# A sparse-attention layer whose projected query rows are laid out in another way and at another time

### What does this kernel compute?

```python
qr = _rmsnorm(hidden_states @ q_a_w.T, q_a_ln_w)            # 192 wide
q = (qr @ q_b_w.T).reshape(b, s, H, NOPE + ROPE)            # 16 heads, 128 + 64
q_nope, q_pe = (q[..., :NOPE], q[..., NOPE:])
q_pe = _rope(q_pe, cos, sin)
c_kv, k_pe = (ckv[..., :KVR], ckv[..., KVR:])               # 64 + 64, the same for all heads
k_pe = _rope(k_pe[:, :, None, :], cos, sin)
kv = (_rmsnorm(c_kv, kv_a_ln_w) @ kv_b_w.T).reshape(b, s, H, NOPE + VDIM)
k_nope, v = (kv[..., :NOPE], kv[..., NOPE:])
...
idx_scores = jnp.einsum('bqh,bhqk->bqk', iw, jax.nn.relu(jnp.einsum('bqhd,bkd->bhqk', iq, ik)))
_, top_idx = jax.lax.top_k(idx_scores, TOPK)                # TOPK = 64
...
allowed = keep & causal[None]
scores = jnp.einsum('bqhd,bkhd->bhqk', qh, kh) * SCALE
scores = jnp.where(allowed[:, None], scores, NEG)
attn = jax.nn.softmax(scores, -1)
out = jnp.einsum('bhqk,bkhd->bqhd', attn, v).reshape(b, s, H * VDIM)
return out @ o_w.T
```

### Which lines change?

The 64 latent rows of two heads are now projected together, 128 rows in one, for all eight pairs, into eight buffers of their own (`qlat`), during and right after the last index scores, while VectorE picks the 64 best; their copies out of PSUM are ScalarE's, the splits of their weights GpSimd's. In the attention steps only the turning rows are projected, those of both heads of a pair together: a projection (and its work on VectorE and GpSimd) in every second step. Of the first pair's queries two halves and not four pass through VectorE ahead of the picking. A head's score is no longer one product over 128 rows but the sum of two over 64 rows, one of the turning and one of the latent part; the two heads use the two halves of TensorE's rows, and a copy of the keys with its halves swapped (`kct2`, four transfers) serves both. The order is by columns first (128, then 256), in each the turning parts of both heads, their latent parts, then their bias products; both heads' scores are announced after the last of them. ScalarE's three passes over the third ternary weight move into the steps of the second to fourth pair, and the weights' scales are read after picking rounds 1, 5 and 8, not 1, 4 and 7. The tables of the rotary part hold no rows of ones and zeros any more.

```diff
-            def attention_weights(i):
-                for x in range(2):
-
-                    sp.wait_ge(q_wlo, i * 2 + (H - 1 + x))
-                    src = a["wq1"][i * 2 + x] if isinstance(i, int) else a["wq1"][bass.ds(i * 2 + x, 1), :, :, :].rearrange("a p k n -> (a p) k n")
-                    sp.dma_start(wi[x][:, :, KVR:P], src).then_inc(in_q[x], 16)
-
-            attention_weights(0)
+            def rotary_weights(p):
+
+                sp.wait_ge(q_wlo, H - 1 + p if p < 2 else rot_at(p - 2) + 1)
+                sp.dma_start(wi[p % 2][:, :, :], a["wq1"][p]).then_inc(in_q[p % 2], 16)
+
+            for p in range(3):
+                rotary_weights(p)
...
+            def rope_a(p, w):
+
+                gp.wait_ge(q_front, QF + 4 * p + 2 * w + 2)
                 ch.step(gp.tensor_tensor(ish[w][:, :], ish[w][:, :], tabs2[:, :], ALU.mult))
-                gp.wait_ge(q_scores, 4 * PAIRS)
-                gp.tensor_tensor(iqa[0][h][:, w * HALF:(w + 1) * HALF], ish[w][:, :], it1[w][:, :], ALU.add).then_inc(q_ready, 1)
+                if p > 1:
+                    gp.wait_ge(a_scores, 8 * (p - 1))
+                else:
+                    gp.wait_ge(q_scores, 4 * PAIRS + 4 * p)
+                gp.tensor_tensor(qrot[p % 2][:, w * HALF:(w + 1) * HALF], ish[w][:, :], it1[w][:, :], ALU.add).then_inc(q_ready, 1)
+
+            def split_lat(p):
+
+                x = (p + 1) % 2
+                whole = wabs[:, :, p * P:(p + 1) * P]
+                gp.wait_ge(q_chunk, 2 * (H + p))
+                ch.step(gp.tensor_copy(wihi[x][:, :, :], whole))
+                gp.tensor_tensor(wilo[x][:, :, :], whole, wihi[x][:, :, :].bitcast(F32), ALU.subtract).then_inc(q_wlo, 1)
+
+            def split_rot(p):
+
+                x = p % 2
+                gp.wait_ge(q_whi, H + 1 + p)
+                gp.tensor_tensor(wilo[x][:, :, :], wi[x][:, :, :], wihi[x][:, :, :].bitcast(F32), ALU.subtract).then_inc(q_wlo, 1)
+
+            def up_ternary(k):
+                gp.wait_ge(j_clip, 2 * k + 2)
+                gp.tensor_scalar(wt[k][:, :], uround[:, :], -1.0, 1.0, ALU.mult, ALU.add).then_inc(j_tern, 1)
...
+            split_rot(0)
+            rope_i(PAIRS - 1, 1, 1)
+            split_lat(0)
             gp.wait_ge(in_i2, 32)
-            for h in range(2):
-                for w in range(2):
-                    rope_first(h, w)
-            split_q(H + 2, 0)
-            split_q(H + 3, 1)
-
-            for k in range(3):
-                gp.wait_ge(j_clip, 2 * k + 2)
-                gp.tensor_scalar(wt[k][:, :], uround[:, :], -1.0, 1.0, ALU.mult, ALU.add).then_inc(j_tern, 1)
-            def rope_a(p, h, w):
-
-                q = q_index(p, h, w)
-                gp.wait_ge(q_front, 2 * q + 2 - QF)
-                ch.step(gp.tensor_tensor(ish[q % 2][:, :], ish[q % 2][:, :], tabs2[:, :], ALU.mult))
-                if p > 1:
-                    gp.wait_ge(a_scores, 8 * (p - 1))
-                else:
-                    gp.wait_ge(q_scores, 4 * PAIRS + 4)
-                gp.tensor_tensor(iqa[p % 2][h][:, w * HALF:(w + 1) * HALF], ish[q % 2][:, :], it1[q % 2][:, :], ALU.add).then_inc(q_ready, 1)
+            split_lat(1)
+            rope_a(0, 0)
+            split_lat(2)
+            rope_a(0, 1)
+            for p in range(3, PAIRS):
+                split_lat(p)
+            up_ternary(0)
+            split_rot(1)
+            up_ternary(1)
 
             for p in range(PAIRS):
                 for s in range(4):
-                    if p < PAIRS - 1:
-                        rope_a(p + 1, s % 2, s // 2)
-                    if s >= 2 and p < PAIRS - 2:
-                        split_q(H + 2 * (p + 2) + s - 2, s - 2)
+                    if p < PAIRS - 1 and s % 2 == 0:
+                        rope_a(p + 1, s // 2)
+                    if s == 3 and p < PAIRS - 2:
+                        split_rot(p + 2)
+                    if p == 4 and s == 1:
+                        up_ternary(2)
...
-            act.sem_inc(q_abs, 1)
-
-            def stage_q(m, x):
-
-                act.wait_ge(in_q[x], (m - x) * 8 + 16 + 8 * H)
-                act.wait_ge(q_wlo, m + (H - 1))
-                act.activation(wi[x][:, :, 0:KVR], pick_k(wabs, m), ACT.Copy).then_inc(q_abs, 1)
-                act.wait_ge(q_abs, m + 2)
-                split_q(m + H, x)
-
-            def pick_k(t, m):
-                return t[:, :, bass.ds(m * KVR, KVR)] if not isinstance(m, int) else t[:, :, m * KVR:(m + 1) * KVR]
+            def split_rot(p):
+
+                act.wait_ge(in_q[p % 2], 8 * H + 16 * (p // 2) + 16)
+                act.wait_ge(q_chunk, 2 * rot_at(p) - 2)
+                act.activation(wihi[p % 2][:, :, :], wi[p % 2][:, :, :], ACT.Copy).then_inc(q_whi, 1)
+
+            def lat_copy(p, w):
+
+                act.wait_ge(q_chunk, 2 * lat_at_(p) + w + 1)
+                if p >= PAIRS - 2:
+                    act.wait_ge(q_scores, 4 * PAIRS + 4)
+                act.activation(qlat[p][:, w * HALF:(w + 1) * HALF], chunk_bank[w][:, :], ACT.Copy, scale=QS1).then_inc(q_plain, 1)
...
-                    stage_q(0, 0)
+                    split_rot(0)
                 if s >= 2:
                     plain_copy(PAIRS - 1, 1, s - 2)
-            stage_q(1, 1)
             for s in range(4):
                 relus(PAIRS - 1, s)
+                if s >= 2:
+                    lat_copy(0, s - 2)
             weight_abs(0)
-            for k in range(3):
-                if k:
-                    weight_abs(k)
-                weight_round(k)
-                if k == 0:
-                    stage_q(2, 0)
-                    stage_q(3, 1)
+            lat_copies(1)
+            weight_round(0)
+            lat_copies(2)
+            weight_clip(0, 0)
+            lat_copies(3)
+            weight_clip(0, 1)
+            lat_copies(4)
+            weight_abs(1)
+            lat_copies(5)
+            lat_copies(6)
+            weight_round(1)
+            lat_copies(7)
+            weight_clip(1, 0)
+            weight_clip(1, 1)
+            weight_abs(2)
+            split_rot(1)
...
-                        stage_q(2 * (p + 2) + s - 2, s - 2)
+                    if s == 2 and p < PAIRS - 2:
+                        split_rot(p + 2)
+                    if s == 1 and p == 1:
+                        weight_round(2)
+                    if s == 1 and p in (2, 3):
+                        weight_clip(2, p - 2)
...
-                    front_first(0, s)
+                    front_a(0, s)
                 accumulate(PAIRS - 1, s)
-            for w in range(2):
-                front_first(1, w)
...
-                if r % 3 == 0:
-
-                    k = r // 3
+                if r in SCALE_AFTER:
+
+                    k = SCALE_AFTER.index(r)
...
-                        front_a(p + 1, s % 2, s // 2)
+                    if p < PAIRS - 1 and s % 2 == 0:
+                        front_a(p + 1, s // 2)
...
+            def project_lat(p):
+
+                pe.wait_ge(q_wlo, lat_at_(p) + 1)
+                for w in range(2):
+                    pe.wait_ge(q_plain, 2 * PAIRS + 2 * (p - 1) + w + 1)
+                    q_products(chunk_bank[w], (p + 1) % 2, w).then_inc(q_chunk, 1)
+
+            def weight_total(k):
+
                 pe.wait_ge(j_abs, k + 1)
                 pe.wait_ge(s_const, 5)
                 pe.matmul(out_bank[:, 2 + k:3 + k], ones1[:, :], wsum[:, 2 + k:3 + k], start=True, stop=True).then_inc(j_tot, 1)
+
+            for p in range(1, PAIRS):
+                project_lat(p)
+                if p in (1, 5, 7):
+                    weight_total((1, 5, 7).index(p))
+            pe.wait_ge(in_kc2, 64)
+
             def scores1(t):
                 p, s = divmod(t, 4)
                 w = s // 2
-                pe.wait_ge(q_ready, max(q_index(p, h, w) for h in range(2)) + 1 - QR0)
+                pe.wait_ge(q_ready, QR0 + 2 * p + w + 1)
+                pe.wait_ge(q_plain, 2 * PAIRS + 2 * p + w + 1)
                 if p == 0:
                     pe.wait_ge(a_bias, (3, 4, 7, 8)[s])
                 if t:
                     pe.wait_ge(a_exp, 4 * t)
-                for h in range(2):
-                    bank = score_bank[h]
-                    for q, (c0, width) in enumerate(((0, P), (P, T))):
-                        pe.matmul(bank[:, c0:c0 + width], iqa[p % 2][h][:, s * T + q * P:s * T + (q + 1) * P], kct[:, s * T:s * T + width],
-                                  start=True, stop=False)
-                        last = pe.matmul(bank[:, c0:c0 + width], identb[:, :], biasb[:, 2 * s + q, 0:width], start=False, stop=True)
-                    last.then_inc(a_scores, 1)
+                for q, (c0, width) in enumerate(((0, P), (P, T))):
+                    rows_q, keys_q = slice(s * T + q * P, s * T + (q + 1) * P), slice(s * T, s * T + width)
+                    for n, (part, keys_) in enumerate(((qrot[p % 2], (kct2, kct)), (qlat[p], (kct, kct2)))):
+                        for h in range(2):
```

(142 more changed lines are left out.)

### What did one profiled run look like?

How to read it: one execution, slowest core, us unless ns; L and a number is a source line. 1 busy time by engine, 2 the same in 40 slices (tenths; PEclk the granted TensorE clock), 3 DMA queues, 4 the chain that set the end, 5 groups by cost and what they waited for, 6 DMA issues and landing times.

```text
span 1011.5 us, 14340 instructions
## 1 busy us (share of the span) xinstructions
PE 879.5 (87%) x4693; PEld 648.6 (64%) x4696; DVE 678.9 (67%) x1496; ACT 574.1 (57%) x1459; POOL 420.9 (42%) x366
## 2 busy tenths in 40 slices
PE   4898798998899899999968775999706999999797
PEld 2556677886688777887724574666404767767586
DVE  7784987677875887532358655566796666666555
ACT  2325455656465555656758755344366777777653
POOL 0013747346454656340038733765621554554000
PEclk9999999999999999999989976999956999999999
DMA  6101000100101000040050011200020000000000
GB/s 223 31 1 37 16 27 17 37 27 1 27 16 48 17 27 17 1 162 0 1 221 1 1 32 32 84 26 18 4 94 1 6 7 6 6 6 2 1 16 26
DMA packets 16257, 33.42 MB, mean 33 GB/s; under 512 B 5952, under 2 KB 9280, under 8 KB 15168
## 3 DMA queue, kind: packets, MB, share of 16 engines
q1 hardware_dynamic: 16192, 32.60, 9.7%
HBM read 31.03 MB, written 1.05 MB: 32 GB/s over the span
## 4 chain that ended last, share of the span: by engine, by line
PE 65%; DVE 21%; ACT 7%; POOL 3%; issue 2%; DVEq 1%; ACTq 1%; DMA 0%; SPq 0%; POOLq 0%
PE ps L1853 8%; PE ps L2202 4%; PE ps L1883 4%; PE ps L1846 4%; PE ps L2168 4%; PE ps L1868 3%; PE ps L2237 3%; PE ps L2291 3%; PE ps L1910 3%; PE ps L2143 3%; PE ps L2210 2%; DVE df L1302 2%; PE ps L1926 2%; PE ps L1887 2%; PE ps L2139 2%
## 5 line engine op out<-in xcount | busy, mean ns | idle before, releaser
L1853 PE MATMUL ps<-yhi,whi 128*128 128x512 f32 x192 | 88.1, 459 | 15.0 <-DVEq L1320 8.6
L1853 PE MATMUL ps<-yhi,wlo 128*128 128x512 f32 x192 | 77.2, 402 | 0.0
L1853 PE MATMUL ps<-ylo,whi 128*128 128x512 f32 x192 | 76.7, 399 | 0.0
L1178 ACT ACTIVATE p<-ps,negm 128x128 f32<-128x128 f32 (+1 forms) x128 | 53.0, 424 | 40.6 <-DVE negm L1743 40.6
L728 POOL TENSOR_TENSOR ish<-ish,tabs 128x512 f32<-128x512 f32 x28 | 35.7, 1274 | 88.2 <-DVE ish L1762 88.2
L549 POOL TENSOR_TENSOR rshq<-rshq,tabqs 128x512 f32<-128x512 f32 x16 | 20.5, 1283 | 118.0 <-DVE rshq L1319 118.0
L1743 DVE TENSOR_REDUCE negm<-ps 128x1 f32<-128x128 f32 (+1 forms) x128 | 39.7, 353 | 43.4 <-PE ps L2204 43.4
L520 POOL TENSOR_TENSOR nf<-nf,nb 128x256 f32<-128x256 f32 x24 | 22.9, 954 | 106.5 <-DVE db L1276 106.5
L1868 PE MATMUL ps<-wo,ot 128*128 128x256 f32 x256 | 60.7, 380 | 0.7 <-ACT ot L820 0.7
L815 ACT ACTIVATE pta<-ps 128x512 f32<-128x512 f32 x32 | 19.2, 599 | 71.7 <-PE ps L1897 71.6
L1302 DVE RECIPROCAL df<-df 128x256 f32<-128x256 f32 x32 | 56.1, 1752 | 1.1
(11 more groups left out here) (344 smaller groups left out, 2843.3 us busy)
## 6 DMA issues: line engine op xcount, KB each, us to landing
wst<-in_wset SPq DMA_DIRECT2D x16, 384.0 KB, 3.1
hw<-in_hw SPq DMA_DIRECT2D x1, 4608.0 KB, 14.9
ust<-in_w SPq DMA_DIRECT2D x3, 1024.0 KB, 5.1
wvst<-in_wv SPq DMA_DIRECT2D x4, 512.0 KB, 3.8
wo<-in_wo SPq DMA_DIRECT2D x8, 256.0 KB, 2.6
wtern<-in_w SPq DMA_DIRECT2D x2, 1024.0 KB, 5.9
wi<-in_wi SPq DMA_DIRECT2D x16, 128.0 KB, 2.1
kt<-in_kt SPq DMA_DIRECT2D x4, 256.0 KB, 4.3
```

Of the source, the lines that this page charges most:

```text
L1178: act.activation(p1[h][:, cols], score_bank[h][:, cols], ACT.Exp, bias=negm1[h][:, q:q + 1], accum_out=sums1[h][:, q:q + 1]).then_inc(a_ex ...
L1853: last = pe.matmul(out_[:, :], wt[x][:, c, mt * P:(mt + 1) * P], yt[:, c, w * HALF:(w + 1) * HALF], start=(m == 0), stop=(m == 5))
```

### How fast was the old version?

| | before |
|---|---|
| median of 3 runs | 1010.55 us (1010.3 to 1012.32) |
| the profiled execution's own time | 1013.26 us |
| its span | 1011.5 us |
| TensorE (PE) matmuls busy | 879.5 us, 87% |
| VectorE (DVE) busy | 678.9 us, 67% |
| ScalarE (ACT) busy | 574.1 us, 57% |
| GpSimd (POOL) busy | 420.9 us, 42% |
| PE, 723 to 768 us (the 64 best are picked) | 8.17 of 45 us, granted clock 0.56 |
| PE, 800 to 936 us (attention steps) | 136.00 of 136 us, granted clock 1.00 |
| PE, 936 to 955 us (last pair, nothing projected) | 15.76 of 19 us, granted clock 1.00 |

### What did the forecast say?

The prediction took TensorE to bound 28 of 32 attention steps, with the chain of waits 0.46 us under it. 1010.5 + 12 - 2.6 + 2 gave about 1021 us, stated as 1020, range 1006 to 1031 us.

### What happened to the run time?

Slower: a run takes 3.4% more time than it did.

| | before | after |
|---|---|---|
| median | 1011.43 us (1010.3 to 1012.64, 4 runs) | 1047.18 us (1043.34 to 1051.09, 4 runs) |
| ratio after / before | | 1.0344, 95% interval 1.0313 to 1.0375 |
| span of the profiled execution | 1011.5 us | 1045.1 us |
| PE matmuls busy | 879.5 us | 909.4 us |
| ScalarE (ACT) busy | 574.1 us | 568.7 us |

The kernel is slower. The last rows cut the 33.6 us between the two spans into stages: 0.5 us up to the picking, 1.6 us in it (36.28 against 34.69 us), 31.4 us in the 32 attention steps (222.31 against 190.93 us), 0.1 us behind them.

The account below looks back on a forecast made before the run.

Parts of the forecast that it names:

- What sets the end: In 28 of 32 attention steps TensorE's 5.77 us bounds, the chain of waits 0.46 us under; the new scores lengthen that chain.
- the 1.8 us for the new scores: Attention steps: both heads' scores end together after 1.8 us, against 0.85 us until the first head's maxima started.
- The sum of a step: Chain-bound attention step: 5.31 + 0.8 = 6.1 us, about the same with a projection; 32 steps lose 12 us.
- a warmer clock at the first steps: First attention steps: a little room for a warmer TensorE clock, taking about 1021 us to 1020.
- a gain of 2.6 us: Ahead of the picking: VectorE loses two of four products with swaps, 2 x (0.6 + 0.72) us gained.
- The 2 us for ScalarE's three passes in the steps: Attention steps: the three ScalarE passes moved into them may cost 2 us together.
- The latent projections: During the picking: the picking is VectorE's work and hides these projections.
- The other side: Attention steps: 64-row pairs overlap fully, scores end after 1.4 us, steps 5.7 us, kernel 1007 us; faster by over 0.2%: chance 0.16.

### Why was the prediction wrong?

The prediction was slower, by 9 us, to 1020 us with at most 1031 us; measured were 1047.18 us against 1011.43 us, 36 us more. The direction and the kind of cause were right; the size was not, because the wait for the new scores was put too low and the clock was left out.

**What sets the end.** The prediction said that the attention steps are TensorE's, 5.77 us each, with a chain of waits (scores, maxima, exponentials, normalising, turning the probabilities) only 0.46 us under it, so that projections taken out win little, and that the new scores lengthen the chain because both heads are announced together at the end. The longer chain is the main cause of the measured loss, and shown: in the kernel after, every step takes the chain's 6.57 us, whether TensorE projects in it or not. With the scores put back to full 128-row products, head after head, and all else of the change kept (the rotary part of the scores left out), the kernel took 1007.95 us. The chain grew by two parts of about equal weight. Announcing both heads together, with the very same products, took that kernel to 1025.78 us, 17.8 us more: its steps went from 5.31 us (5.77 us where it projects) to 6.01 us everywhere, so the chain grew by 0.70 us. The 64-row products in place of the full ones then add 0.56 us to each step (6.57 us) and 21.4 us between the medians (1025.78 to 1047.18 us). In the kernel before, the late announcement alone took it from 1013.59 to 1020.12 us.

**Where it failed: the 1.8 us for the new scores.** The prediction put 0.87 us for the 64-row products over 256 columns, read from the chain of waits in the index scores, 0.5 us for those over 128 columns and 0.4 to 0.5 us for bias products and changes of rows. The trace after has 1.06 us, 0.65 us and 0.54 us, and the maxima start 2.25 us after the scores. The 0.87 us were a piece of a chain, seven of eight records, and not the time from the first product to whatever follows it. TensorE's timeline of the kernel before has the same four products:

```profile
719.28 0.50 PE L2143 MATMUL ps<-qrhi,wilo 64*128 64x512 f32 x1
719.29 0.70 PE L2168 MATMUL ps<-ikt,iq1a 64*128 64x256 f32 x3
...
720.05 0.60 PE L2168 MATMUL ps<-ikt,iq1b 64*128 64x256 f32 x3
720.57 0.51 PE L2139 MATMUL ps<-qrhi,wihi 128*128 128x512 f32 x1
```

From the first of them to the next other product are 720.57 - 719.29 = 1.28 us, a part of which they share with the product ahead of them.

More than half of what 64-row products cost over full-row ones (6.57 - 6.01 = 0.56 us per step, 18 us in 32 steps) is the changes between half and full rows: with one change forth and back fewer, and the same products, the step fell by 0.30 us to 6.26 us and the kernel to 1032.64 us. The 0.26 us left over full rows may be the other change or the 64-row products themselves; no run tells these apart.

**The sum of a step.** 5.31 + 0.8 = 6.1 us was forecast, 6.57 us = 5.31 + 0.70 + 0.56 us measured. The missing 0.46 us have three parts. The prediction's own figures, 1.8 less 0.85 us until the first head's maxima start, give 0.95 us and not 0.8: 0.15 us per step were lost in the subtraction. The maxima start 1.17 us later than before (2.25 against 1.08 us), which is 0.22 us more than 0.95. And the change from turning the probabilities (full rows) to the scores (half rows) lay outside the 1.8 us: the turning now starts 0.47 us ahead of the scores and not 0.38. In 32 steps the 0.46 us are 15 us, more than half of what was missed. The forecast of nearly one length for steps with and without a projection did hold (6.57 us in both).

**What was not counted: the clock.** The prediction allowed for a warmer clock at the first steps. Instead, TensorE now idles 1.5 us in each step that projects nothing, and three later steps ran partly at half clock, 8.09 us each, 4.6 us in the profiled run. All four profiled kernels with 1.5 us of idle time in about every second step had two or three such steps. The kernel with full rows head after head idled only 0.8 us in the steps that project nothing and had none (clock 1.00 from 780 us to the last scores), and in the kernel before, TensorE was busy from 800 to 936 us without a break and had none either. No run changed the idle time alone. The first step got 1.9 us longer (8.03 us between the first two maxima, 6.11 us before) in spite of the work during the picking, as TensorE had been idle from 756 to 766 us but for one small product, and both ran at half clock.

**The smaller terms.** Outside the steps the prediction had a gain of 2.6 us, and the two profiles have a loss of 2.1 us. VectorE's work ahead of the picking did go away (the picking follows the last index scores by 1.6 instead of 3.9 us), but the index scores ended 2.8 us later in this trace, so that the picking started at 730.50 against 729.98 us. In the profiles of the other kernels with the change's projections it started between 727.40 and 732.29 us, so one profile cannot place this. The picking itself took 1.6 us longer because of two small operations of VectorE (below); in the kernel that makes the swapped keys later it took 34.7 us, as before the change. The 2 us for ScalarE's three passes in the steps were nothing: two of them fell into steps of 6.57 us, in time that ScalarE spends waiting (2.70 us per step), and the third into a step with a half-clock part, which was no longer than the other two of that kind (8.09 us). The latent projections were hidden by the picking, as said. The prediction's terms add up to 1021.9 us, of which it said 1020.

**The other side.** Scores that end after 1.4 us, and 1007 us, did not come about (with 0.85 us taken off, these scores would also give steps of 5.86 us and not 5.7). The 1007.95 us of the kernel with the old form of the scores are near that number by another way.

### What carries over to other kernels?

Where two bounds lie close together (here 5.77 us of TensorE's work and 5.31 us of a chain of waits), work taken off the one wins no more than the distance, and any delay in the other beyond the distance is paid in every step: 0.70 us more in the chain made steps of 5.31 us 0.70 us longer and steps of 5.77 us 0.24 us longer. Products that serve two consumers are best finished one consumer after the other: splitting the announcement was worth 17.8 us of 1025.78 us at equal work. Each excursion from half-row to full-row products and back cost 0.3 us per step here, so the full-row products that go with a block of half-row ones belong on one side of it as far as possible. Even then the step stayed 0.25 us longer than with full rows (6.26 against 6.01 us).

### What did the hardware show that was not expected?

- A change from 64-row to 128-row products and back, for no more than two small bias products, costs 0.3 us: 6.57 against 6.26 us per step.
- TensorE's granted clock fell to half within single steps although the engine was busy for 4.94 of 6.50 us in steps without a projection and for 6.42 of 6.50 us in those with one, and never idle for more than 1.07 us at a time. It stayed at full in the kernel with full rows head after head, where the idle times of a step without a projection are 0.30 and 0.49 us. The number of such steps differs between profiles of much the same work (three in this profile, two in that of the kernel with fewer changes of rows). This may be part of why the four times after spread over 7.8 us (1043.34 to 1051.09 us): the fastest run has the highest mean clock (0.962) and the slowest the lowest (0.951). But the kernel before spread over 5.5 us in eleven runs (1008.79 to 1014.29 us) too.
- Two of VectorE's small bias operations, which take 0.47 us together in one place, took 2.04 us (after, at 763.94 us) and 2.12 us (before, at 765.23 us) in another. After, they stood ahead of the first scores and explain the 1.6 us of the longer picking; the cause of the long ones was not looked for.
